# Three attention stages re-ordered: layer-3 scores in two PSUM buffers, layer-2 lags moved, layer-1 expert attention one group earlier

**Trace summary.** How to read it: one execution, slowest core, us unless ns; L and a number is a source line. 1 busy time by engine, 2 the same in 40 slices (tenths; PEclk the granted TensorE clock), 3 DMA queues, 4 the chain that set the end, 5 groups by cost and what they waited for, 6 DMA issues and landing times. The chain is left out here.

```text
span 3211.1 us, 66655 instructions
## 1 busy us (share of the span) xinstructions
PE 2643.7 (82%) x24651; PEld 1759.5 (55%) x24686; DVE 2083.1 (65%) x5077; ACT 1277.0 (40%) x1968; POOL 518.9 (16%) x941
## 2 busy tenths in 40 slices
PE   4867679995999999999997888877979776777357
PEld 3634346663566566566664555555657554555227
DVE  6789769993454554554544677776840386877784
ACT  3558768870000000000001656553543343443264
POOL 0012210000000000000000000001421434666204
PEclk9988789997999999999998888887999898999789
DMA  3110000002311311211210000000013220000001
GB/s 91 30 61 1 0 25 15 13 7 106 106 53 55 105 53 60 98 53 64 94 53 12 15 11 10 10 1 29 27 34 105 79 62 3 0 0 0 8 0 52
DMA packets 55129, 128.60 MB, mean 40 GB/s; under 512 B 9669, under 2 KB 21317, under 8 KB 53962
## 3 DMA queue, kind: packets, MB, share of 16 engines
q1 hardware_dynamic: 47466, 106.36, 10.0%
q0 software_dynamic: 7520, 20.34, 2.1%
HBM read 109.37 MB, written 17.30 MB: 39 GB/s over the span
## 5 line engine op out<-in xcount | busy, mean ns | idle before, releaser
L1418 PE MATMUL banks<-l1f_xe,l1f_w 128*128 128x512 f32 x1024 | 486.1, 597 | 10.7 <-DVE l1f_xe L1617 10.7
L1617 DVE TENSOR_TENSOR l1f_xe<-l1f_hT,l1f_rwb 128x512 f32<-128x512 f32 x256 | 173.5, 693 | 299.4 <-PE banks L1420 276.9
L1420 PEld LDWEIGHTS banks<-l1f_w,l1f_xe 128*128 128x128 f32 x2048 | 269.1, 192 | 123.0 <-issue 123.0
L1623 DVE TENSOR_TENSOR l1f_ae<-l1f_aoT,l1f_rwb 128x512 f32<-128x512 f32 x256 | 172.8, 691 | 160.2 <-PE banks L1448 155.7
L1420 PE MATMUL banks<-l1f_w,l1f_xe 128*128 128x128 f32 x2048 | 269.9, 275 | 0.0
L1418 PEld LDWEIGHTS banks<-l1f_xe,l1f_w 128*128 128x128 f32 x1024 | 177.0, 192 | 141.4 <-issue 126.8
L1448 PE MATMUL banks<-l1f_ae,l1f_w 128*128 128x512 f32 x512 | 225.0, 598 | 1.4 <-DVE l1f_ae L1623 1.4
L214 POOL COPY x<-xn 128x512 f32 (+1 forms) x16 | 9.8, 611 | 972.1 <-DVE xn L1647 972.1
L1448 PEld LDWEIGHTS banks<-l1f_ae,l1f_w 128*128 128x128 f32 x512 | 97.0, 192 | 118.1 <-issue 115.9
L1097 DVE TENSOR_REDUCE l2a_top<-banks 128x16 f32<-128x1024 f32 x64 | 78.3, 1224 | 64.8 <-PE banks L1044 64.3
L1044 PE MATMUL banks<-l2a_kbd,l2a_qT 64*64 64x512 f32 x512 | 82.2, 715 | 45.6 <-DVE l2a_prob L1100 45.6
(11 more groups left out here) (499 smaller groups left out, 6197.7 us busy)
## 6 DMA issues: line engine op xcount, KB each, us to landing
l1f_rwb<-l1f_shares SPq DMA_DIRECT2D x128, 512.0 KB, 4.5
l0a_ctxT<-in_ctxT SPq DMA_DIRECT2D x16, 256.0 KB, 2.6
l2f_sent<-l0f_zero SPq DMA_DIRECT2D x4, 1024.0 KB, 7.0
l1a_ctxT<-in_ctxT SPq DMA_DIRECT2D x16, 256.0 KB, 2.6
l2c_ctxT<-in_ctxT SPq DMA_DIRECT2D x16, 256.0 KB, 2.6
l2e_rows<-l2f_sent SPq DMA_DIRECT2D x16, 256.0 KB, 2.9
l2f_answers<-l2e_y POOLq DMA_DIRECT2D x16, 256.0 KB, 2.7
l3p_ctxT<-in_ctxT SPq DMA_DIRECT2D x16, 256.0 KB, 2.6
```

What stands on the lines that cost most here:

```text
L1418: pe.matmul(bank, w[:, n, e, :], xe[:, e % NB, :], start=(e == 0), stop=(e == E - 1))
L1420: last = pe.matmul(v_bank[:, D * j:D * j + D], xe[:, e % NB, P * j:P * j + P], w[:, 2, e, :], start=(e == 0 and j == 0), stop=(e == E - 1) ...
L1617: dve.tensor_tensor(xe[:, e % NB, :], hT[:, m, :], rwb[:, m, e, :], ALU.mult).then_inc(s.xe_ready, 1)
L1623: dve.tensor_tensor(ae[:, e % NB, :], aoT[:, m, :], rwb[:, m, e, :], ALU.mult).then_inc(s.ae_ready, 1)
```

**Timings so far.**

| | us |
|---|---|
| median of 3 runs (range) | 3215.64 (3213.81 to 3218.95) |
| profiled execution, its own time | 3212.88 |
| its span in the trace | 3211.1 |
| TensorE busy (share of the span) | 2643.7 (82%) |
| VectorE busy | 2083.1 (65%) |
| ScalarE busy | 1277.0 (40%) |
| GpSimd busy | 518.9 (16%) |
| 2700 to 3000 us (layer-3 attention): TensorE, VectorE, ScalarE, GpSimd busy | 227.1, 240.9, 122.2, 193.9 |
| 1850 to 2150 us (layer-2 attention): TensorE, VectorE, ScalarE busy | 245.9, 221.3, 179.5 |
| 1000 to 1600 us (layer-1 feed-forward): TensorE, VectorE busy | 599.5, 319.5 |

**Task.**

```python
# layer 1, feed-forward: every token weighs 16 experts; one causal attention over the weighted inputs
rw = gating(h, sim_matrix, gates)                      # (tokens, 16), softmax over the experts kept
q, k, v = (sum_e (rw_e * h) @ proj_e for proj in (q_proj, k_proj, v_proj))
y = sum_e (rw_e * (softmax(q k^T / sqrt(128) + causal) v)) @ o_proj_e

# layer 2, attention: 16 heads of 8; each token chooses one context row, keys and values are its projection
# layer 3, attention: 16 heads of 8, positions rotated, and key n is seen by a token only if
#                     0 <= segment(token) - n <= 4
out = softmax(q k^T / sqrt(8) + mask) v @ Wo           # x = x + out in each part
```

**Change tried.** Layer-3 attention: the scores of even and odd tiles go to two buffers of two full banks each, and the score matmuls of tile t wait for VectorE to have read tile t - 2, not t - 1. Contraction goes by row tiles of 64 (four score matmuls of 512 columns, with block-diagonal keys of 8 x 128 columns) where it went by 32 (eight of 256 columns, keys of 4 x 64 for each sequence). The mask was made on GpSimd with four operations; now ScalarE takes the distance to the middle of the window, GpSimd compares it once, and TensorE multiplies the flag by a matrix with NEG on its diagonal. ScalarE also copies the queries and the values, which GpSimd did.

Layer-1 feed-forward: the two small weights of the gate are loaded first and have their own semaphore; the four large ones are waited for at the first projection. The attention of group n - 1 now runs in step n, between the output projections of group n - 2.

Layer-2 attention: the lags of the core go from 12..15 to 14..17; the residual sum and its statistics become two functions, at lags 17 and 18; the spreading of the values goes from lag 10 to 15.

```diff
         orow = sb("orow", [P, D])
-        kbd = sb("kbd", [P, 2, 2, 4, S])
+        kbd = sb("kbd", [P, 2, H // 2, P])
...
-        top = sb("top", [P, 16])
-        prob = sb("prob", [P, 2, 16, S])
+        top = sb("top", [P, 2, H])
+        prob = sb("prob", [P, 2, H, S])
...
 
-        scores = k.banks[:, 0:4, 0:4 * S].rearrange("p a (b n) -> p a b n", n=S)
+        scores = [k.banks[:, 2 * par:2 * par + 2, :].rearrange("p a (h n) -> p (a h) n", n=S) for par in range(2)]
...
-            pool.wait_ge(s.cleared, 1)
+            if mask:
+                mask.prepare(pool)
 
             def prepare(t, j):
 
                 par = j % 2
-                if mask and mask.copy:
-                    mask.copy(pool, t, par, s.score_psum)
+                if mask:
+                    mask.make(pool, t, par, s.score_psum)
                 wait(pool, s.score_psum, t - 1)
                 settle(pool, k)
-                pool.tensor_tensor(kbd[:, par],
-                                   r.kT[:, bass.ds(P * t, P)].rearrange("p (b n) -> p b n", b=2).unsqueeze(2).to_broadcast([P, 2, 4, S]),
-                                   k.headmask.unsqueeze(1).unsqueeze(3).to_broadcast([P, 2, 4, S]), ALU.mult)
-                pool.tensor_copy(qT[:, par], r.qT[:, bass.ds(P * t, P)]).then_inc(s.q_ready, 1)
-
-            def prepare_v(t, j):
-
-                par = j % 2
-                wait(pool, s.o_psum, t - 1)
-
-
-                wait(pool, s.q_ready, upto(t + 3, k.NT))
-                for p in range(2):
-                    settle(pool, k)
-                    pool.tensor_copy(
-                        vbd[64 * p:64 * p + 64, par].rearrange("p b (a e) (f n) -> p (b a) (e f) n", e=2, f=2)[:, :, 0:4:3, HD * p:HD * p + HD],
-                        r.v2[64 * p:64 * p + 64, bass.ds(2 * t, 2), :].rearrange("p b (a e n) -> p (b a) e n", e=2, n=HD)
-                    ).then_inc(s.v_ready, 1)
-                    pool.wait_ge(s.v_ready, 2 * t + 1 + p)
+                pool.tensor_tensor(kbd[:, par], r.kT[:, bass.ds(P * t, P)].unsqueeze(1).to_broadcast([P, H // 2, P]),
+                                   k.headmask8.unsqueeze(2).to_broadcast([P, H // 2, P]), ALU.mult).then_inc(s.q_ready, 1)
 
             def add_bias(t, j):
                 if bo and j == TG - 1:
...
                     settle(pool, k)
...
 
         @block.tensor
         def _(pe):
             pe.wait_ge(s.weights, 16 * 2)
+            pe.wait_ge(s.never_ready, 1)
 
             def score(t, j):
                 par = j % 2
                 pe.wait_ge(s.q_ready, t + 1)
-                wait(pe, s.centred, t)
-                if mask:
-                    rhs = mask.rhs(pe, t, par)
-                    for a in range(4):
-                        pe.matmul(scores[:, a], k.identb[:, :], rhs, start=True, stop=False, skip_group_check=True)
-                for a in range(4):
-                    lo = 32 * a
+                pe.wait_ge(s.qT_ready, t + 1)
+                wait(pe, s.centred, t - 1)
+                rhs = mask.rhs(pe, t, par)
+                for a in range(2):
+                    pe.matmul(ps[2 * par + a], never[:, :], rhs, start=True, stop=False, skip_group_check=True)
+                for a in range(2):
+                    rows = slice(64 * a, 64 * a + 64)
                     for b in range(2):
-                        last = pe.matmul(scores[S * b:S * b + S, a].rearrange("p h n -> p (h n)"),
-                                         qT[lo:lo + 32, par, S * b:S * b + S],
-                                         kbd[lo:lo + 32, par, b].rearrange("p h n -> p (h n)"), start=not mask, stop=True,
+                        keys = slice(S * b, S * b + S)
+                        last = pe.matmul(ps[2 * par + a][keys, :], qT[rows, par, keys], kbd[rows, par, :, keys], start=False, stop=True,
                                          skip_group_check=True)
                 last.then_inc(s.score_psum, 1)
...
+            act.wait_ge(s.cleared, 1)
+
+            def copy_q(t, j):
+                wait(act, s.score_psum, t - 1)
+                settle(act, k)
+                act.copy(qT[:, j % 2], r.qT[:, bass.ds(P * t, P)]).then_inc(s.qT_ready, 1)
+                if mask:
+                    mask.distance(act, t, j % 2)
+
+            def copy_v(t, j):
+
+                par = j % 2
+                wait(act, s.o_psum, t - 1)
+                settle(act, k)
+                for p in range(2):
+                    act.copy(vbd[64 * p:64 * p + 64, par].rearrange("p b (a e) (f n) -> p (b a) (e f) n", e=2, f=2)[:, :, 0:4:3, HD * p:HD * p + HD],
+                             r.v2[64 * p:64 * p + 64, bass.ds(2 * t, 2), :].rearrange("p b (a e n) -> p (b a) e n", e=2, n=HD))\
+                        .then_inc(s.v_ready, 1)
+
+            pipeline(act, k.NT, [(0, copy_q), (2, copy_v), (2, copy_pT), (1, exp)], unroll=TG)
 
         @block.vector
         def _(dve):
...
+                dve.tensor_reduce(top[:, par], scores[par], AX_X, ALU.max).then_inc(s.max_ready, 1)
                 dve.wait_ge(s.max_ready, t + 1)
                 wait(dve, s.pT_psum, t - 1)
-                dve.tensor_tensor(prob[:, par].rearrange("p (a b) n -> p a b n", a=4), scores,
-                                  top[:, :].rearrange("p (a b) -> p a b", a=4).unsqueeze(3).to_broadcast([P, 4, 4, S]),
-                                  ALU.subtract).then_inc(s.centred, 1)
+                dve.tensor_tensor(prob[:, par], scores[par], top[:, par].unsqueeze(2).to_broadcast([P, H, S]), ALU.subtract)\
+                    .then_inc(s.centred, 1)
 
             def normalise(t, j):
                 par = j % 2
...
+        self.add_x(dve, t, r)
+        self.stats_x(dve, t, r)
+
...
@@ -1361,10 +1374,10 @@
 
         @block.sync
         def _(sp):
+            sp.dma_start(sim[:, 0, :], k.dram["L1_ffn_sim_matrix"]).then_inc(s.gate_weights, 16)
+            sp.dma_start(gates[:, :], k.dram["L1_ffn_gates"]).then_inc(s.gate_weights, 16)
             for n, name in enumerate("qkvo"):
                 sp.dma_start(w[:, n], k.dram[f"L1_ffn_{name}_proj"]).then_inc(s.weights, 16)
-            sp.dma_start(sim[:, 0, :], k.dram["L1_ffn_sim_matrix"]).then_inc(s.weights, 16)
...
         def _(pe):
-            pe.wait_ge(s.weights, 16 * 6)
-
...
                 pe.wait_ge(s.xe_ready, E * g + e + 1)
                 if e == 0:
+                    pe.wait_ge(s.weights, 16 * 4)
                     wait(pe, s.q_copied, g)
                     wait(pe, s.v_copied, g)
...
                     if e == 2 and live(0):
                         turn(n)
-                    if e == 3 and live(2):
-                        score(n - 2)
                     if e == 4 and live(0):
                         logits(n, m(0))
-                    if e == 8 and live(2):
-                        turn_p(n - 2)
-                    if e == 11 and live(2):
-                        weigh(n - 2)
                     if e == 14 and live(0):
                         turn_rw(n)
                     if live(1):
                         qkv(n - 1, e)
-                if live(2):
-                    for e in range(E):
+                for e in range(E):
+                    if e == 3 and live(1):
+                        score(n - 1)
+                    if e == 12 and live(1):
+                        turn_p(n - 1)
+                    if e == 15 and live(1):
+                        weigh(n - 1)
+                    if live(2):
                         out(n - 2, e)
 
...
                 if live(0):
                     copy_hT(n, m(0))
-                if live(2):
-                    exp(n - 2)
-                if live(0):
                     gate_exp(n)
-                if live(2):
-                    copy_pT(n - 2)
-                    copy_ao(n - 2, m(2))
-                if live(0):
                     copy_rwT(n)
                 if live(1):
                     copy_qkv(n - 1)
+                    exp(n - 1)
+                    copy_pT(n - 1)
+                    copy_ao(n - 1, m(1))
                 if live(2):
...
                     if e == 5 and live(3):
                         new_x(n - 3, m(3))
-                    if e == 7 and live(2):
-                        centre(n - 2)
-                    if e == 9 and live(2):
-                        normalise(n - 2)
                     if 8 <= e <= 13 and live(0):
                         gate(n, chain, e - 8)
-                if live(2):
-                    for e in range(E):
+                for e in range(E):
+                    if e == 6 and live(1):
+                        centre(n - 1)
+                    if e == 9 and live(1):
+                        normalise(n - 1)
+                    if live(2):
                         weigh_ao(n - 2, m(2), e)
...
-            pipeline(pool, k.NT, [(16, lambda t, r: core.copy_mv(pool, t, r)), (9, at_group(keep_q))], unroll=RING, behind=8)
```

(99 more changed lines are left out.)

**Effect.** The edit saved 2.7% of the run time.

The kernel after takes 3128.73 us (median of 4 runs, 3124.09 to 3130.71) against 3216.3 us for the kernel before (now the median of 4 runs): ratio 0.9726, 95% interval 0.9709 to 0.9742, so 87.6 us less. Its profiled execution has a span of 3125.5 us, 85.6 us under the one of before.

What follows compares the result with a forecast made beforehand. It took no engine as full in layer-3 attention, TensorE as held behind VectorE in layer 2 and full mid-layer 1. Terms of 40, 27 and 17 us took 84 off 3215.6: 3132 us; no range, but near 3232 us if it failed.

Steps and rivals of the forecast that it cites:

- 40 us in the layer-3 attention: Layer-3 attention: a second score buffer and copies off GpSimd save 0.65 us a tile over 64 tiles, 40 us.
- 27 us in the layer-2 attention: Layer-2 attention: new lags put VectorE's group work in different steps; 35 us back less about 8 us, 27 us.
- 17 us in the layer-1 feed-forward: Layer-1 feed-forward: only the ends move; gate about 10 us sooner, 12 us at the end, 5 us lost: 17 us.
- the clock might rise and add to the gain: Both attention stretches: TensorE's clock, granted at 0.93 and 0.88, may rise with fewer gaps; no size given.
- half of TensorE's 53 us of waits: Layer-2 attention: half of TensorE's 53 us of waits in 300 us comes back, 35 us over some 410 us.
- 8 us for more lag: Layer-2 attention: two or three more steps of lag cost about 8 us.
- 4.4 us a tile: Layer-3 attention: a tile goes from 5.08 to 4.4 us, VectorE's own work being about 4.2 us.
- nothing but VectorE and TensorE would hold a tile up: Layer-3 attention: with a second score buffer and copies off GpSimd, VectorE runs almost without gaps, 4.4 us a tile.
- a chain through ScalarE and GpSimd at 6 us a tile: Layer-3 attention, strongest way to fail: ScalarE and GpSimd's keys pace it, 60 us slower there, whole near 3232 us.
- the early load of the gate's weights: Layer-1 feed-forward start: the gate, waiting 11.4 us for weights queued behind four large ones, starts some 10 us sooner.
- The move of the attention: Layer-1 feed-forward: last group's attention no longer bare, 12 us won; first group's bare at the start, 5 us lost.

**Why the total was right and its three terms were not.**

The prediction said 3132 us, 84 us less, as the sum of 40 us in the layer-3 attention, 27 us in the layer-2 attention and 17 us in the layer-1 feed-forward. The kernel takes 3128.7 us, 87.6 us less, but the stages gave 11.7, 66.5 and 5.8 us. The direction was right for all three; the total was met by luck, because two terms that were too large made up for one that was too small.

The main cause of the gain is the layer-2 attention: with its part of the change alone the kernel took 3140.9 us for 3214.1, and the stage 384.7 us for 453.3. It has two halves.

- TensorE's clock gives about 33 us of it, as measured with VectorE's old order. In the kernel before, VectorE did the sum and statistics of new x, the choice of context rows and the spreading of values in one of four steps. TensorE stood for 1.78 and 2.44 us behind it, and the scores and transposes that followed took 1.99 and 1.97 us in place of 1.09; the granted clock was 0.88 over 300 us, and in the group shown it was 1.00 over 2010.5 to 2011.0 us, 0.50 over 2011.3 to 2018.0 us and 1.00 again over 2018.3 to 2019.0 us. With 15 useless matmuls put into those gaps, VectorE's order unchanged, the clock was granted at 1.00 (over 1850 to 2150 us, for 0.88) and the stage fell from 453.3 to 420.1 us. At most 5 us of these 33 may come from one projection that moved with them. The prediction said that the clock might rise and add to the gain, and gave it no price in the sum. This is the step that failed here, and it could have been read ahead: the scores of one tile took 1.99 us and those of the next 1.09 us in the timeline of before.
- The order of VectorE's work gives the rest, 33 us (420.1 to 386.8). The prediction had half of TensorE's 53 us of waits in 300 us come back, 35 us over the stage, less 8 us for more lag: 27 us. So this part was near, and its mechanism holds: those waits fell from 4.7 to 1.9 us a group of four tiles. Its two sizes partly made up for each other. From the gaps filled to the change as it stands, a group went from 24.4 to 21.6 us, 45 us over 16 groups, of which the stage shows 33, so the longer start and end took some 12 (an estimate from the traces). It needed more than the collision with new x, though: with the core's lags moved alone the stage still took 418.5 us at a clock of 0.93. The split of new x and the later spreading of values brought the other half of the stage's gain, clock included; which of the two did it is open.

In the layer-3 attention the prediction had 4.4 us a tile, from VectorE's 4.2 us of work and a second score buffer, and 40 us over 64 tiles (5.08 less 4.4 is 0.68 us a tile, or 43.5 us, so the sum was a little low); it was 4.81 us. The step that failed is that nothing but VectorE and TensorE would hold a tile up. The copy of mean and variance stands in GpSimd's program ahead of the next tile's mask and keys, and the trace of the kernel after has them in that order (2815.30, 2815.61 and 2815.94 us). That copy waits until VectorE has done the statistics of new x, 3.38 us in one group, the keys then start late (1.90 us each), and TensorE stands for 1.8 to 2.0 us, once in four tiles. It could have been read ahead: in the kernel before the same copy waited 1.76 us, and TensorE then stood 2.64 us where it stood 0.99 at another tile. With that copy one step later, and nothing else changed, the stage took 306.4 us for 327.8, a tile 4.48 us, the clock went from 0.94 to 1.00 and the kernel to 3112.9 us. So the prediction's figure for a tile was about what this design gives without that one wait. As in the layer-2 attention, the wait costs more than its own length: per tile, TensorE's waits fell by only 0.1 us, since a new wait for the exponential came (17.1 us in 260), while its busy time for the same work fell by 0.24 us with the clock. No run took the parts of the layer-3 change singly, so what the second score buffer, the cheaper mask and the moved copies gave each is open.

The way in which the prediction saw the change fail, a chain through ScalarE and GpSimd at 6 us a tile, did not come at that size in the layer-3 attention. A short form of it did: in the kernel after GpSimd waited 77.6 us in 260 for ScalarE's distance before the mask and the keys, and TensorE stood 0.2 to 0.6 us for those keys at one more tile in four, some 6 us in all. The distance operation, 344 ns each, brought no reload of tables: the only table load of the stage (1.28 us, at 2603.51 us) stands before its first exponential, and behind it 64 exponentials alternate with copies and distances.

In the layer-1 feed-forward the early load of the gate's weights did what was said: 10.6 us less until the first query projection of an expert (39.1 to 28.5 us from the stage's start), and 10.6 us less for the whole stage (1014.1 to 1003.5 us) in the run that had this load without the move of the attention. The move of the attention was the step that failed. It was priced as 12 us won at the end for 5 us lost at the start. It won 7.8 us at the end, and the stretch from the first to the last projection grew by 12.6 us. The prediction left out the full middle, where the attention's matmuls, waits and VectorE's part of it now stand between output projections that are themselves only just fed: in 600 us TensorE did 2597 matmuls where it does 2628 with the attention in its old place. With the attention put back the stage took 1003.5 us for 1008.3, and the kernel 3120.3 us, 5 to 8 us less than the change as it stands. The 12.6 us have two parts, with 0.8 us won back in the last group. The step with the first group's attention took 54.8 us for 48.8: three waits of TensorE there (1.39, 3.83 and 0.68 us) came, and one of 2.74 us went away. And each of 13 full groups took 60.37 us for 59.80, 7.4 us in all, of which 4.1 are waits for the weighted outputs, 0.3 us at a time; for the other 3 the trace names no wait.

**What to carry to other kernels.**

A term for TensorE's clock belongs in the sum wherever the same matmul shows two durations in the timeline: price a gap as its own length and, besides, the work behind it at the duration that the timeline shows there (here 1.99 us for 1.09 behind gaps of 1.78 and 2.44 us, but 1.09 us still behind gaps of up to 1.70 us in the same stage of the kernel after), and test the price by filling the gap with work that nobody reads. Before an engine is called free, read its program in order: here a copy of 0.19 us, which waited 3.38 us for VectorE, had the next mask and keys behind it. A move that empties the ends of a full pipeline has to be checked in its middle, where a fraction of a microsecond counts once per group (here 0.57 us in each of 13).

**What the runs showed of the hardware.**

With 15 fp32 matmuls of 128 columns (9 of them in 2.17 us, 0.24 us each) added to each of 16 groups, the kernel took 3180.35 us for 3214.07, 34 us less, and the granted clock over 1850 to 2150 us was 1.00 where it was 0.88. In the kernel before, with gaps of 1.78 and 2.44 us and 0.66 us of work between them, the granted clock was 0.50 from 2011.3 to 2018.0 us, 5.63 us of TensorE's work among them; in the kernel after, the scores took 1.09 us behind gaps of 1.53 to 1.70 us in the same stage, and the clock was 1.00 over the 250 us from 1800. In the layer-3 attention after, a gap of 2.00 us before 2720.36 us was followed by mask matmuls of 1.03 us and scores of 1.99 us, one of 2.00 us before 2798.26 us by 0.60 and 1.94 us, one of 1.80 us before 2817.89 us by 0.61 and 1.10 us and then transposes of 1.97 us, and one of 1.81 us before 2701.82 us by 0.60, 1.09 and 1.09 us. GpSimd's product of two 128x512 operands took 1.04 us and that of two 128x1024 operands 1.90 us, so doubling the keys cost it 0.86 us a tile.
